# A transformer layer with experts: first and second halves of q and k projected together, normalisation and bfloat16 copies on another engine, loads reordered

## The edit

The first 64 rows of q's and of k's weights become one block of 128, the other 64 rows of both a second block, so one product gives the low halves of q and k and the next the high halves. VectorE rotates with four full-partition multiplies, a subtraction and an addition. ScalarE normalises (scale and shift per token) and makes all four bfloat16 copies; VectorE makes all four subtractions, a chunk later than before; GpSimd has no part in the loop. The transposed chunk has one buffer, and its waits are per quarter. x is loaded first, weights and biases come through ScalarE's queue, the shared expert's weights later. The first stack is loaded once chunks 0 to 3 are stored, and the rows of the six terms alternate in it. The constants of ones for the stacks are loaded, not set, and the bfloat16 constants come in that type. The loop over chunks is unrolled.

```diff
-        xn_t = [carve(DC * CH).rearrange("p (c n) -> p c n", c=DC) for _ in range(2)]
-        gel = [carve(CH) for _ in range(3)]
+        xn_t = carve(DC * CH).rearrange("p (c n) -> p c n", c=DC)
+        at_w = cursor[0]
+        gel_c = carve(CH)
...
-            sp.dma_start(const[:, :], io["const"]).then_inc(s_c, 16)
...
+            def load_x(n):
+                if n >= 2:
+                    sp.wait_ge(s_xt, DC * (n - 1))
+                for t in range(CT):
+                    sp.dma_start(x_in[n % 2][:, t, :], x_chunk[n][:, t, :]).then_inc(s_x[n % 2], 16)
...
                     for r, term in enumerate(TERMS):
-                        src = qk_parts[which, term[which], g * G * HD:(g + 1) * G * HD, b * S:(b + 1) * S]
-                        sp.dma_start(stack[r * HD:(r + 1) * HD, :, :],
+                        src = qk_parts[term[which], g, which * C // 2:(which + 1) * C // 2, b * S:(b + 1) * S]
+                        sp.dma_start(stack[r:KR:len(TERMS), :, :],
                                      src.rearrange("(j d) n -> d j n", j=G)).then_inc(s_stack[g], 16)
...
+            def store(n):
+                sp.wait_ge(s_vout, n + 1)
+                sp.dma_start(v_tiles[:, n * CT:(n + 1) * CT],
+                             v_out[n % 2].rearrange("p t h w -> p t (h w)")).then_inc(s_pst[n % 2], 16)
+                for a in range(2):
+                    sp.wait_ge(s_parts, 2 * n + a + 1)
+                    sp.dma_start(qk_parts[:, a, :, n * CH:(n + 1) * CH].rearrange("b p n -> p b n"),
+                                 parts[n % 2][:, a]).then_inc(s_pst[n % 2], 16)
+            load_x(0)
+            sp.dma_start(const[:, :], io["const"]).then_inc(s_c, 16)
+            load_x(1)
+            sp.dma_start(rope, io["rope"]).then_inc(s_rld, 16)
+            sp.dma_start(constb[:, :].bitcast(u16), io["constb"][:, 0:5 * P]).then_inc(s_cb, 16)
+            ones = io["constb"][0:3 * 32, 5 * P:7 * P].rearrange("(a r) n -> a r n", a=3)
+            sp.dma_start(stack_k[0][KR:KM].rearrange("p j n -> p (j n)").bitcast(u16).rearrange("p (r n) -> p r n", r=32), ones).then_inc(s_kone, 16)
+            for n in range(NCH):
+                if n < NCH - 2:
+                    load_x(n + 2)
+                if n == 1:
+                    load_shared()
+                if n == NCH // B + 1:
                     for i in range(2):
-                        sp.wait_ge(s_pst[i], 16 * 3 * (NCH - 2) // 2)
+                        sp.wait_ge(s_pst[i], 16 * 3 * (NCH // B) // 2)
                     load_unit(0)
-                sp.wait_ge(s_vout, n + 1)
...
+                if n >= 1:
+                    store(n - 1)
+            store(NCH - 1)
...
-            def split_k(n, k):
...
+            for a, n in enumerate(("wq", "wk")):
+                for h in range(2):
+                    act.dma_start(w_in[a * C // 2:(a + 1) * C // 2, h, :], io[n][h * C // 2:(h + 1) * C // 2, :]).then_inc(s_pw, 16)
+            act.dma_start(w_in[:, 2, :], io["wc"]).then_inc(s_pw, 16)
+            act.dma_start(out_w, io["wo"].rearrange("(c p) n -> p c n", p=P)).then_inc(s_pw, 16)
+            act.dma_start(cv_w, io["wv"]).then_inc(s_pw, 16)
+            act.dma_start(gate_w[0:E, :], io["gate"]).then_inc(s_pw, 16)
+            for a, n in enumerate(("bq", "bk")):
+                for h in range(2):
+                    act.dma_start(b_proj[a * C // 2:(a + 1) * C // 2, h:h + 1],
+                                  io[n][h * C // 2:(h + 1) * C // 2].rearrange("(p a) -> p a", a=1)).then_inc(s_bp, 16)
+            act.dma_start(b_proj[:, 2:3], io["bc"].rearrange("(p a) -> p a", a=1)).then_inc(s_bp, 16)
+            act.dma_start(b_v[:, :], io["bv"].rearrange("(a n) -> a n", a=1).broadcast_to([P, C])).then_inc(s_bv, 16)
+            act.dma_start(out_b[:, :], io["bo"].rearrange("(a n) -> a n", a=1).broadcast_to([P, D])).then_inc(s_bv, 16)
+            def normalise(n):
+                act.wait_ge(s_mv, n + 1)
+                for t in range(CT):
+                    i = nc.scalar.activation(x_in[n % 2][:, t, :], x_in[n % 2][:, t, :], ACT.Identity,
+                                             bias=shift[:, t:t + 1], scale=rstd[:, t:t + 1])
+                i.then_inc(s_xn, 1)
+            def xt_copy(n):
+                for c in range(DC):
+                    act.wait_ge(s_xt, DC * n + c + 1)
+                    nc.scalar.copy(xn_t[:, c, :], psum[:, c, :]).then_inc(s_xte, 1)
+            def first_parts(n):
+                for a in range(2):
+                    act.wait_ge(s_rope, 2 * n + a + 1)
+                    if n >= 1:
+                        act.wait_ge(s_rest, 2 * (n - 1) + a + 1)
+                    nc.scalar.activation(gel[a], rot[a], ACT.Gelu).then_inc(s_gel, 1)
+                for a in range(2):
+                    act.wait_ge(s_gel, 2 * n + a + 1)
+                    if n >= 2:
+                        act.wait_ge(s_pst[n % 2], 16 * 3 * (n // 2))
+                    nc.scalar.copy(parts[n % 2][:, a, 0, :], gel[a]).then_inc(s_high, 1)
+            def second_parts(n):
+                for a in range(2):
+                    act.wait_ge(s_rest, 2 * n + a + 1)
+                    nc.scalar.copy(parts[n % 2][:, a, 1, :], rest[a]).then_inc(s_mid, 1)
             act.wait_ge(s_pw, 16 * N_PW)
             for a in range(3):
                 act.wait_ge(s_wt, a + 1)
-                nc.scalar.copy(w_t[:, a, :, :], psum[:, a, :].rearrange("p (c n) -> p c n", c=DC)).then_inc(s_wte, 1)
...
+                nc.scalar.copy(w_t[:, a, :, :], psum[:, 4 + a, :].rearrange("p (c n) -> p c n", c=DC)).then_inc(s_wte, 1)
+            normalise(0)
+            xt_copy(0)
+            act.wait_ge(s_wt, 5)
+            nc.scalar.copy(cv_t, psum[:, 7, 0:C]).then_inc(s_wte, 1)
+            nc.scalar.copy(sh13[:, :, H:H + E], psum[:, 7, C:C + DC * E].rearrange("p (c n) -> p c n", c=DC)).then_inc(s_wte, 1)
+            for n in range(NCH):
+                if n >= 1:
+                    first_parts(n - 1)
                 act.wait_ge(s_pc, n + 1)
-                if k >= 1:
+                if n == 0:
+                    act.wait_ge(s_bp, 16 * 5)
+                if n >= 1:
                     act.wait_ge(s_vp, n)
-                nc.scalar.activation(gel[2], psum[:, 6, :], ACT.Gelu, bias=b_proj[:, 2:3]).then_inc(s_gc, 1)
...
+                nc.scalar.activation(gel_c, psum[:, 6, :], ACT.Gelu, bias=b_proj[:, 2:3]).then_inc(s_gc, 1)
+                if n == 0:
+                    act.wait_ge(s_wt, 6)
+                    nc.scalar.copy(out_wt[:, :], psum[:, 3, :]).then_inc(s_wte, 1)
+                if n < NCH - 1:
+                    normalise(n + 1)
+                if n >= 1:
+                    second_parts(n - 1)
+                if n < NCH - 1:
+                    xt_copy(n + 1)
+            first_parts(NCH - 1)
+            second_parts(NCH - 1)
...
-            def transposes(n, k):
+            def transposes(n):
                 pe.wait_ge(s_xn, n + 1)
-                if k >= 1:
-                    pe.wait_ge(s_xte, n)
+                if n == 1:
+                    pe.wait_ge(s_wte, 6)
                 for c in range(DC):
+                    if n >= 1:
+                        pe.wait_ge(s_xte, DC * (n - 1) + c + 1)
                     for t in range(CT):
-                        i = nc.tensor.transpose(psum[:, c, t * P:(t + 1) * P], x_in[k % 2][:, t, c * P:(c + 1) * P], ident)
...
+                        i = nc.tensor.transpose(psum[:, c, t * P:(t + 1) * P], x_in[n % 2][:, t, c * P:(c + 1) * P], ident)
+                    i.then_inc(s_xt, 1)
+            def project(n, which, bank, done):
+                for c in range(DC):
+                    if which == 2:
+                        pe.wait_ge(s_xte, DC * n + c + 1)
+                    i = nc.tensor.matmul(psum[:, bank, :], w_t[:, which, c, :], xn_t[:, c, :], start=c == 0, stop=c == DC - 1)
+                i.then_inc(done, 1)
+            transposes(0)
+            pe.wait_ge(s_wte, 3)
+            for n in range(NCH):
+                if n >= 1:
+                    pe.wait_ge(s_gc, n)
+                project(n, 2, 6, s_pc)
+                if n == 0:
                     for c in range(DC):
-                        i = nc.tensor.matmul(psum[:, bank, :], w_t[:, which, c, :], xn_t[k % 2][:, c, :],
-                                             start=c == 0, stop=c == DC - 1)
-                    i.then_inc(done, 1)
-                if k < NCH - 1:
-                    transposes(n + 1, k + 1)
+                        i = nc.tensor.transpose(psum[:, 3, c * P:(c + 1) * P], out_w[:, c, :], ident)
+                    i.then_inc(s_wt, 1)
+                if n >= 1:
+                    pe.wait_ge(s_xf, n)
+                project(n, 0, 4, s_px)
+                if n >= 1:
+                    pe.wait_ge(s_yf, n)
+                project(n, 1, 5, s_py)
+                if n < NCH - 1:
+                    transposes(n + 1)
                 pe.wait_ge(s_gc, n + 1)
```

(189 more changed lines are left out.)

89 lines of the change are left out of this document (16 added, 73 removed).

## The program it belongs to

```
x_n = layernorm(x)
ckv = gelu(x_n @ CKV_w.T + b)              # 128 columns
Q = gelu(rope(x_n @ CQR_w.T + b))          # 128 columns, 8 heads of 16
K = gelu(rope(x_n @ CKR_w.T + b))
V = ckv @ CV_w.T + b
rope(x): x1, x2 = halves of x;  x * cos + concat(-x2, x1) * sin
x = x + (causal softmax attention of Q, K, V) @ OUT_w.T + b
x = x + experts(layernorm(x))              # shared one and top 2 of 8 routed
```

## Where the time went without the edit

| before | |
|---|---|
| median of 3 executions | 1662.39 us (1656.36 to 1664.05) |
| profiled execution | 1662.75 us, its span 1661.0 us |
| busy over the span: PE, DVE, ACT, POOL | 91%, 52%, 31%, 16% |
| busy from 100 to 120 us: PE, DVE, ACT, POOL | 16.18, 19.07, 6.37, 4.30 us |
| transposes of the normalised chunks (PE), 128 in all | 20.0 us |
| the 64 products of V (PE) | 9.2 us |
| q's split on DVE, mean of its copy, subtraction, copy, subtraction | 421, 942, 1194, 1046 ns |
| k's split on POOL, the same four | 802, 1444, 653, 1440 ns |

### One profiled run, no edit

How to read it: one execution, slowest core, us unless ns; L and a number is a source line. 1 busy time by engine, 2 the same in 40 slices (tenths; PEclk the granted TensorE clock), 3 DMA queues, 4 the chain that set the end, 5 groups by cost and what they waited for, 6 DMA issues and landing times.

```text
span 1661.0 us, 22745 instructions
## 1 busy us (share of the span) xinstructions
PE 1511.2 (91%) x6818; PEld 793.0 (48%) x6819; DVE 860.6 (52%) x2114; ACT 507.5 (31%) x1066; POOL 264.5 (16%) x330
## 2 busy tenths in 40 slices
PE   4887599999989998699999993699999999999996
PEld 2444133334433332255555552566666666666663
DVE  4899898888768882266666648511111111111111
ACT  1222026666656667422111110011111111111111
POOL 2222200000000000000000000133333333333332
PEclk9999669999999999799999996799999999999998
DMA  7336920061070000044444430033333333333332
GB/s 249 114 127 129 217 44 4 4 80 31 5 112 5 4 5 8 22 139 142 160 146 161 138 114 18 26 57 63 63 66 67 69 64 63 63 63 65 67 67 35
DMA packets 85430, 127.83 MB, mean 77 GB/s; under 512 B 15368, under 2 KB 48072, under 8 KB 85232
## 3 DMA queue, kind: packets, MB, share of 16 engines
q1 hardware_dynamic: 69296, 89.20, 20.4%
q0 software_dynamic: 16064, 37.76, 13.2%
HBM read 78.24 MB, written 48.50 MB: 76 GB/s over the span
## 4 chain that ended last, share of the span: by engine, by line
PE 78%; DVE 11%; DMA 5%; issue 3%; ACT 1%; SPq 1%; POOL 0%; DVEq 0%; ACTq 0%; POOLq 0%
PE psum L911 30%; PE psum L922 16%; PE psum L821 8%; PE psum L803 7%; PE psum L783 7%; PE psum L882 3%; PE psum L894 2%; DVE arena L1066 2%; PE psum L871 2%; DMA arena<-arena 1%; DMA arena<-qk_parts 1%; DVE x L1242 1%; DVE stats L982 1%; PE psum L749 1%; PE psum L786 1%
## 5 line engine op out<-in xcount | busy, mean ns | idle before, releaser
L911 PE MATMUL psum<-arena,xg_t 128*128 (+2 forms) x1648 | 508.6, 462 | 0.2 <-issue 0.2
L1066 DVE TENSOR_REDUCE arena<-psum 128x1 f32<-128x512 f32 (+3 forms) x640 | 349.2, 605 | 77.8 <-PE psum L783 46.0
L911 PEld LDWEIGHTS psum<-arena,xg_t 128*128 128x128 f32 x1648 | 306.3, 191 | 156.2 <-issue 2.6
L651 ACT ACTIVATE arena<-psum 128x512 f32<-128x512 f32 (+3 forms) x640 | 302.4, 537 | 206.9 <-PE psum L806 114.6
L922 PE MATMUL psum<-arena,act_t 128*128 (+3 forms) x618 | 282.4, 592 | 1.3 <-ACT act_t L680 1.3
L1134 DVE TENSOR_TENSOR act_sb<-psum,silu 128x352 f32<-128x352 f32 x103 | 54.1, 525 | 412.1 <-ACT silu L700 412.1
L783 PE MATMUL psum<-arena 96*128 96x512 bf16 (+3 forms) x640 | 231.3, 377 | 21.2 <-DVE arena L1066 10.2
L803 PE MATMUL psum<-arena 99*128 99x512 bf16 (+3 forms) x640 | 215.9, 355 | 9.9 <-DMA arena<-arena 6.2
L566 POOL COPY cur_i<-idx_i 128x1 int32 (+1 forms) x71 | 52.1, 734 | 880.9 <-DVE idx_i L1250 874.7
L700 ACT ACTIVATE silu<-psum 128x352 f32<-128x352 f32 x103 | 47.9, 465 | 428.1 <-PE psum L911 428.1
L922 PEld LDWEIGHTS psum<-arena,act_t 128*128 128x128 f32 (+1 forms) x618 | 117.5, 190 | 121.7 <-issue 99.5
(11 more groups left out here) (141 smaller groups left out, 1095.4 us busy)
## 6 DMA issues: line engine op xcount, KB each, us to landing
arena<-qk_parts SPq DMA_DIRECT2D x48, 256.0 KB, 13.2
arena<-in_w SPq DMA_DIRECT2D x16, 704.0 KB, 4.7
arena<-in_x SPq DMA_DIRECT2D x8, 1024.0 KB, 6.8
x<-in_x SPq DMA_DIRECT2D x32, 256.0 KB, 2.8
xn_rows<-xg SPq DMA_DIRECT2D x32, 256.0 KB, 2.0
out_rows<-y_sb SPq DMA_DIRECT2D x32, 256.0 KB, 2.0
qk_parts<-arena SPq DMA_DIRECT2D x16, 384.0 KB, 3.4
v_rows<-arena SPq DMA_DIRECT2D x8, 512.0 KB, 2.9
```

The source lines that it names most:

```text
L651: nc.scalar.activation(probs[:, at_b % PS, d * P:], psum[:, NA + at_b % NBK, 0:CH - d * P], ACT.Exp, scale=float(HD) ** -0.5).then_inc(s_e, 1)
L911: i = nc.tensor.matmul(psum[:, bank + k % 2, 0:w], xg_t[:, k % 2, c, :], rhs, start=c == 0, stop=c == DC - 1)
L1066: nc.vector.tensor_reduce(m_raw[:, n % 2, u, i, j:j + 1], psum[:, at_a % NA, 0:w], AX.X, ALU.max).then_inc(s_ar, 1)
```

## Measured

The edit saved 2.8% of the run time.

| | before | after |
|---|---|---|
| median | 1661.05 us (1656.36 to 1664.05, 4 runs) | 1614.67 us (1612.9 to 1615.37, 4 runs) |
| ratio | | 0.9717, 95% interval 0.9705 to 0.9729 |
| span of the profiled execution | 1661.0 us | 1613.6 us |

A forecast was written before the change was run, and what follows sets the result against it. The prediction took VectorE to bound the projection loop; 21 us saved there plus 11 in front, early stacks and longer tail cancelling, less 2 for shared bandwidth, gave 1632 us, between 1621 and 1643.

The forecast's parts named there:

- VectorE sets the pace: Projection loop: VectorE bounds it, busy 19.1 of 20 us, with statistics of successive chunks starting 17.66 us apart.
- The period of 14.6 us: Projection loop: new time per chunk, with VectorE needing 13.4 us and neither engine wholly hiding the other.
- The 0.6 to 1.2 us added for imperfect overlap: Projection loop: with a single x^T buffer neither VectorE nor TensorE hides the other wholly, hence 14.6 us a chunk.
- The loop was to give 21 us: Projection loop: 7 x 3.0 us saved at 14.6 us a chunk.
- 11 us saved in front by loading x first: Kernel start: x first and weights in a second queue let projections start at 21 to 22 us, not 32.90.
- The early first stack: Between loop and attention: stacks loaded after chunk 3 arrive in time for the first row maxima, worth 2 to 3 us.
- a longer tail of the last chunk: End of loop: chunk 7's tail passes between VectorE and ScalarE twice, costing 2 to 3 us.
- Attention and experts keep their pace: After the loop: attention and experts run as before, so the sum of about 32 us reaches the end nearly whole.
- The way to the other side: Projection loop: the split between ScalarE and VectorE serialises, 22 us a chunk, 1680 us total; slower had chance 0.02.
- the 2 taken off for shared bandwidth: Kernel start: 2 us subtracted from the summed saving because loads share bandwidth.
- the 30 us forecast: Whole kernel: about 32 us saved, less 2 for shared bandwidth at the start.

## Review

### Why the prediction was half right: the way and the main cause, not the size

The main cause of the 46 us: VectorE set the pace of the projection loop, and the change took so much work off it that TensorE sets it now. The chunk period fell from 17.66 to 13.14 us, with TensorE busy 19.8 to 20.0 of 20 us. With the old loop kept and only the stacks and ones changed the kernel took 1642.6 us, so the new loop, with its first loads, is worth 28.0 of the 46.4 us. The other 18.4 came with the stacks and ones, 14.3 of them behind the loop, where the prediction had put nothing; some 4 lie before and in the first products and are not shown to come from them.

- **"VectorE sets the pace."** Right. Work given back to VectorE in the new loop lengthened the period step by step: with normalisation back it was 14.24 us, with q and k also projected apart 16.23 us, and in the old loop it is 17.66. From 60 to 120 us VectorE was busy 57.6, 57.3 and 57.2 us in these three, the same share of every period, so the period went as its work; with the whole change it was busy 55.1. The last step, from 16.23 to 17.66, also holds the split, the unrolling and the order of the waits, which were not taken apart.
- **The period of 14.6 us.** This step failed: it was 13.14. VectorE was priced at 13.4 us a chunk and was busy about 12.1 (18.2 to 18.5 of 20 us). The savings were subtracted from a period of 17.6 us, of which only 16.8 (19.07 of 20 us) was work; the single prices held (a subtraction without GpSimd beside it took 0.69 us, priced at 0.7). TensorE was priced at about 14 from its busy times in the old trace, with 3 us for transposes and values where its own rows give 3.65 ((20.0 + 9.2)/8). But there it ran in pieces, with a granted clock of 0.84 between 80 and 100 us and 13.64 us for the first chunk's products. At a clock of 1.00 and without gaps its products take 10.32 us a chunk and all its work 13.14. The 0.6 to 1.2 us added for imperfect overlap with one x^T buffer were not there: between 48 and 135 us TensorE waited 0.5 us in all, none of it for that buffer, whose copies go quarter by quarter behind the transposes. The loop was to give 21 us; from the first product to the first maxima the traces show 32.6, of which 5.5 were already there with the old loop and the new stacks.
- **11 us saved in front by loading x first.** This step failed: the first product started at 32.4 instead of 32.9 us. The price looked at x alone, which had landed at 19.5 us behind thirteen other loads (not eleven). x did land early (VectorE began on it at 9.0 us), but the weights landed only at 21.7 us, because the second chunk of x and the 2 MB rotation tables were asked for at the same time and shared about 300 GB/s. With these and the bfloat16 constants held until the weights were there, the weights landed at 13.0 us, the first product started at 23.7 and the kernel took 1606.9 us. Second, normalising on ScalarE put chunk 0 behind the weight copies in that engine's order: with normalisation on VectorE the first product started at 27.0 us and the kernel took 1611.2.
- **The early first stack, worth 2 to 3 us, taken as cancelled by a longer tail of the last chunk.** The gain was right: with the old loop the faster landing gave some 2.5 us, though TensorE had been seen waiting 10.2 us for the stack. That wait lay beside other work that ended almost as late. The longer tail was not there: from the end of the last chunk's products to the first maxima it took 8.2 us, and 8.5 with the old loop and the new stacks.
- **"Attention and experts keep their pace."** This step failed, and it is the largest of what was missed: from the first row maximum to the end took 14.3 us less, 1469.5 instead of 1483.8. The old loop with new stacks took 1469.5 us there as well. Some 9 us of it are a reload of a stack that held up a 12 KB transfer behind it: TensorE waited 6.15 us and then ran 6 us at a granted clock of 0.51. With the 16 rows of each load again side by side, instead of every sixth, the loads took twice as long (14.6 us against 7.4), a wait of 6.7 us came back, and the kernel took 1627.4 us. The other 5.7 us are one small VectorE operation held to the end of GpSimd's memset of ones; with the memset put back it stalled 3.5 us and the kernel took 1617.7 us. The diff showed both edits, and the prediction gave neither a price.
- **The way to the other side**, a serialised loop of 22 us a chunk, did not happen.

So the errors had opposite signs and partly cancelled: 8.5 us too many in front (11, less the 2 taken off for shared bandwidth, where 0.5 came), 11.6 too few up to the first maxima and 14.3 too few behind them. Together that is the 17.4 us between the 30 us forecast and the 47.4 us of the two profiles.

### What to carry to other kernels

- When work leaves the pacing engine, the new period is the work of the next engine without its gaps, if its inputs come piece by piece; here 13.14 us, where the busy time in the old trace suggested 14 and more. What is saved on the pacing engine is subtracted from its busy time, not from the period.
- An edit that looks like bookkeeping (which partitions a load writes, which engine sets constants) is priced by what stands behind or beside it. Here, look in the old trace for an operation far longer than others of its shape, and for a small transfer queued behind a large one.
- Asking for data first helps only if what is asked for beside it does not share the bandwidth; hold back what is needed later. And an engine that takes over a job takes it at its own place in its order, which can be late for the first chunk.

### What the runs showed of the hardware that was not expected

- Twelve loads of 256 KB, each into 16 partitions: about 125 GB/s (96 to 131 in short slices) with the 16 side by side, about 220 GB/s (193 to 232) with every sixth of 96; median landing time 14.6 against 7.4 us with all else equal.
- A VectorE operation of 0.17 us (128x16, float32 in, bfloat16 out, both in SBUF) took 5.84 and 3.68 us beside a GpSimd memset and ended 0.03 us after it both times, while row maxima from PSUM and a small reduction in SBUF ran on beside the same memset.
- A wait of 6.15 us of TensorE in the middle of attention was followed by 6 us at a granted clock of 0.51, so it cost about 9 us; a wait of 6.7 us in another run was followed by 6 us at 0.50.
- ScalarE took 805 ns for a normalising pass of 128x512 that took VectorE 543.
